# A new order and split of rounding, summing and copying work over four engines

### Which function is being tuned?

```python
# x: (4, 512, 512), ctx: (4, 512, 128)
x = x + gat_two_layers(ctx, adj=layernorm(x))   # here: one neighbour per row
def act_quant(x):     # per row
    scale = 127.0 / clip(max(abs(x)), 1e-5)
    return clip(round(x * scale), -128, 127) / scale
def weight_quant(w):  # one scale for the whole matrix
    scale = 1.0 / clip(mean(abs(w)), 1e-5)
    return clip(round(w * scale), -1, 1) / scale
def bitlinear(x, w): return einsum('bsd,fd->bsf', act_quant(x), weight_quant(w))
h = silu(bitlinear(layernorm(x), W1))           # W1: (2048, 512)
x = x + bitlinear(h, W2)                        # W2: (512, 2048)
```

### Which lines change?

The lists of four engines get another order, and items change their engine. POOL rounds W1 pieces 3, 6, 7 and W2 pieces 5, 6 (before: W1 0, 1, 3, 5, 4 and W2 3, 0, 2, 5), ACT W1 1, 0, 5, 4 and W2 4, 7, 3, 1 (before: W1 2, 6 and W2 1, 4, 6, 7), DVE W1 2 and W2 0, 2 (before: W1 7). PE takes tile 1 of h first, both in the first blocks of the first product and in turning and projecting, and turns the first half of tile 0 in the midst of the projections. Rounding h goes to ACT once, to POOL once and to DVE twice (before: ACT three times, POOL once). Tile 0 is now the one that is finished last. No computation is added or removed but a few matmuls of `keep_clock`.

```diff
--- before.py
+++ after.py
@@ -657,22 +657,18 @@
         link.add(nc.gpsimd.memset(phalf[:], 0.5))
         graph_squares()
         row_distances()
-        round_x(0)
         root(0)
-        round_piece(0, 0)
-        round_piece(0, 1)
         dequant_x(0)
+        root(1)
+        round_x(1)
         round_piece(0, 3)
-        root(1)
+        spread_factors()
         dequant_x(1)
-        round_piece(0, 5)
-        round_piece(0, 4)
-        spread_factors()
-        round_piece(1, 3)
-        round_piece(1, 0)
-        round_piece(1, 2)
+        round_piece(0, 6)
+        round_piece(0, 7)
+        round_piece(1, 5)
+        round_piece(1, 6)
         round_h(1, 0)
-        round_piece(1, 5)
 
     def tensor_program(pe):
         def proof_read():
@@ -822,49 +818,48 @@
         gat_second(1, 1)
         gat_second(1, 2)
         gat_second(1, 3)
-        keep_clock(6, bank[3])
+        keep_clock(5, bank[3])
         turn_x(0)
-        keep_clock(8, bank[3])
+        keep_clock(14, bank[3])
         weight_total(0)
         keep_clock(3, bank[3])
         proof_rows()
-        keep_clock(8, bank[3])
         turn_x(1)
-        keep_clock(1, bank[3])
+        keep_clock(7, bank[3])
+        hidden(1, 1)
+        hidden(0, 1)
         hidden(0, 0)
         hidden(1, 0)
-        hidden(1, 1)
-        hidden(0, 1)
-        hidden(0, 3)
-        proof_read()
-        keep_clock(3, bank[1])
-        hidden(1, 3)
+        keep_clock(2, bank[3])
         hidden(0, 2)
         hidden(1, 2)
-        keep_clock(3, bank[1])
+        keep_clock(5, bank[3])
+        hidden(1, 3)
+        hidden(0, 3)
         weight_total(1)
+        proof_read()
         keep_clock(14, bank[1])
+        turn_h(1, 1)
+        turn_h(1, 0)
+        turn_h(0, 1)
+        keep_clock(1, bank[1])
+        project(1, 5)
+        project(1, 6)
+        project(1, 4)
+        project(0, 4)
+        project(0, 7)
+        project(0, 6)
         turn_h(0, 0)
-        keep_clock(2, bank[1])
-        turn_h(0, 1)
-        turn_h(1, 0)
-        turn_h(1, 1)
+        project(0, 5)
+        project(1, 0)
+        project(1, 7)
+        project(1, 1)
+        project(0, 1)
+        project(0, 0)
+        project(1, 2)
+        project(1, 3)
         project(0, 2)
         project(0, 3)
-        project(1, 2)
-        project(1, 3)
-        project(0, 5)
-        project(0, 0)
-        project(0, 4)
-        project(1, 0)
-        project(1, 5)
-        project(0, 1)
-        project(0, 7)
-        project(0, 6)
-        project(1, 7)
-        project(1, 6)
-        project(1, 4)
-        project(1, 1)
 
     def scalar_program(act):
         def warm(function):
@@ -982,19 +977,18 @@
         others(0)
         others(1)
         copy_pick(0)
-        copy_pick(1)
         others(2)
         others(3)
+        norm_a()
+        norm_b0()
         norm_ctx()
-        copy_hops(0)
-        norm_a()
-        copy_hops(1)
         norm_w0()
-        norm_b0()
+        sum_piece(0, 0)
+        copy_y()
         exp_first(0)
         exp_first(1)
         exp_first(2)
-        sum_piece(0, 0)
+        sum_piece(0, 1)
         exp_first(3)
         norm_w1()
         exp_second(0)
@@ -1002,31 +996,33 @@
         sum_piece(0, 4)
         square_x(0)
         exp_second(1)
+        sum_piece(0, 5)
         sum_piece(0, 6)
-        sum_piece(0, 7)
+        square_x(1)
+        sum_piece(0, 8)
         act.wait_ge(warmed, 1)
         warm(ACT.Silu)
-        round_piece(0, 2)
-        square_x(1)
-        round_x(1)
-        round_piece(0, 6)
+        round_piece(0, 1)
+        round_piece(0, 0)
+        round_piece(0, 5)
         sum_piece(1, 1)
-        sum_piece(1, 2)
+        round_piece(0, 4)
+        silus(0, 0)
+        sum_piece(1, 0)
+        sum_piece(1, 5)
         silus(1, 0)
-        silus(0, 0)
-        sum_piece(1, 5)
-        sum_piece(1, 4)
-        sum_piece(1, 6)
+        sum_piece(1, 7)
+        sum_piece(1, 8)
+        silus(1, 1)
         silus(0, 1)
-        silus(1, 1)
+        round_piece(1, 4)
+        round_h(1, 1)
+        round_piece(1, 7)
+        copy_hT(1, 1)
+        copy_hT(0, 1)
+        round_piece(1, 3)
         round_piece(1, 1)
-        round_h(0, 0)
-        round_h(0, 1)
-        round_h(1, 1)
-        round_piece(1, 4)
-        copy_hT(0, 1)
-        round_piece(1, 6)
-        round_piece(1, 7)
+        copy_hT(0, 0)
 
     def vector_program(dve):
         link = Chain(dve, chain)
@@ -1183,10 +1179,11 @@
         nc.vector.memset(b1_plus[:], 0.0).then_inc(b_zero, 1)
         largest(0)
         largest(1)
+        copy_pick(1)
         largest(2)
         largest(3)
-        copy_y()
-        sum_piece(0, 1)
+        copy_hops(0)
+        copy_hops(1)
         elu_first(0)
         elu_first(1)
         elu_first(2)
@@ -1197,45 +1194,47 @@
         centre(0)
         largest_of_x(0)
         factor_x(0)
-        sum_piece(0, 5)
+        round_x(0)
         elu_second(1)
         add_attention(1)
-        sum_piece(0, 8)
         centre(1)
+        sum_piece(0, 7)
+        largest_of_x(1)
+        factor_x(1)
+        copy_xT(0)
         weight_scale(0)
-        largest_of_x(1)
-        copy_xT(0)
-        factor_x(1)
-        sum_piece(1, 0)
+        round_piece(0, 2)
+        proof()
+        copy_xT(1)
+        clip(0, 1)
         clip(0, 0)
-        copy_xT(1)
-        proof()
-        clip(0, 1)
-        round_piece(0, 7)
+        sum_piece(1, 2)
+        sum_piece(1, 3)
+        clip(0, 2)
+        sum_piece(1, 4)
+        hidden_max(0, 0)
         clip(0, 3)
-        sum_piece(1, 3)
+        sum_piece(1, 6)
         hidden_max(1, 0)
-        clip(0, 2)
-        hidden_max(0, 0)
-        sum_piece(1, 7)
-        sum_piece(1, 8)
         weight_scale(1)
-        hidden_max(0, 1)
-        scale_h(0)
         hidden_max(1, 1)
         scale_h(1)
-        copy_hT(0, 0)
+        hidden_max(0, 1)
+        dequant_h(1)
+        scale_h(0)
+        round_h(0, 1)
+        clip(1, 3)
+        clip(1, 4)
         dequant_h(0)
+        round_piece(1, 0)
+        clip(1, 0)
+        round_h(0, 0)
+        copy_hT(1, 0)
+        clip(1, 1)
+        round_piece(1, 2)
         clip(1, 2)
-        copy_hT(1, 0)
-        dequant_h(1)
-        clip(1, 3)
-        clip(1, 0)
-        copy_hT(1, 1)
-        clip(1, 1)
-        clip(1, 4)
+        result(1)
         result(0)
-        result(1)
 
     sync_program(nc.sync)
     gpsimd_program(nc.gpsimd)
```

### What did one profiled run look like?

One profiled execution on the slowest core, in us unless ns is written; L12 is line 12 of the kernel. 1 busy time (PEld: TensorE's weight loads), 2 busy tenths in 40 slices (PEclk: granted clock), 3 DMA queues, 4 the chain that ended last, 5 costly groups with the idle time before them and its releaser, 6 DMA issues.

```text
span 59.8 us, 833 instructions; the slowest of 8 cores (58.9 to 59.8 us)
## 1 busy us (share of the span) xinstructions
PE 50.1 (84%) x236; PEld 23.9 (40%) x240; DVE 38.3 (64%) x79; ACT 41.4 (69%) x67; POOL 35.0 (59%) x61
## 2 busy tenths in 40 slices
PE   0999999998789999994798889499996999999100
PEld 0344566476444443342334244144543574443000
DVE  3263260009999489987899598799699889325500
ACT  1818758951999399399799915999999999700000
POOL 4720039999987887630598899988299880000000
PEclk9999999999999999999999999999999999999999
DMA  0690999999989999999999998500000000000450
GB/s 0 189 300 27 227 325 326 292 319 327 315 308 367 312 353 286 315 308 345 361 290 348 353 301 281 209 11 0 0 0 0 0 5 0 16 0 11 171 174 22
DMA packets 4332, 11.66 MB, mean 195 GB/s; under 512 B 481, under 2 KB 481, under 8 KB 4322
## 3 DMA queue, kind: packets, MB, share of 16 engines
q1 hardware_dynamic: 4176, 11.28, 60.8%
q10 hardware_dynamic: 146, 0.26, 1.2%
HBM read 11.02 MB, written 0.52 MB: 193 GB/s over the span
## 4 chain that ended last, share of the span: by engine, by line
PE 43%; ACT 15%; issue 13%; POOL 12%; DVE 10%; POOLq 0%; DVEq 0%; ACTq 0%
PE bank_pair L789 12%; PE bank_pair L683 11%; PE bank_pair L726 6%; ACT hidden L963 5%; PE bank_pair L776 4%; POOL w1q L639 4%; ACT w2q L911 4%; PE bank_pair L712 3%; PE bank_pair L702 3%; POOL x_rstd L616 3%; PE bank_pair L687 3%; POOL x_absmax_ln L622 3%; ACT h_rounded L970 2%; ACT w2q L916 2%; DVE elu_exp_first L1066 1%
## 5 line engine op out<-in xcount | busy, mean ns | idle before, releaser
L683 PE MATMUL bank_pair<-clock_fill 128*128 128x512 bf16 x65 | 18.8, 418 | 1.5 <-DVE clock_fill L1182 1.4
L683 PEld LDWEIGHTS bank_pair<-clock_fill 128*128 128x128 bf16 x68 | 6.9, 107 | 8.6 <-issue 2.8
L769 PE MATMUL bank_pair<-w1q,xqT 128*128 128x512 bf16 x32 | 7.4, 378 | 1.4 <-ACT hidden L963 0.8
L1060 DVE TENSOR_REDUCE w_sums<-ff_raw 128x1 f32<-128x1024 f32 (+1 forms) x8 | 8.0, 1011 | 0.7 <-DMA ff_raw<-in_ff 0.6
L726 PE MATMUL bank_pair<-w,hT 128*128 128x512 f32 x16 | 7.1, 597 | 0.5 <-DVE hT L1067 0.5
L639 POOL TENSOR_SCALAR w1q<-ff_raw,w_scale 128x1024 int16<-128x1024 f32 x5 | 5.6, 1122 | 3.2 <-DVE w_scale L1120 3.2
L789 PE MATMUL bank_pair<-w2q,hqT 128*128 128x512 bf16 x31 | 6.9, 379 | 0.1
L572 POOL TENSOR_TENSOR hidden<-x_graph 128x2048 f32<-128x2048 f32 x1 | 3.6, 3602 | 5.1 <-DMA x_graph<-in_x 5.1
L566 POOL TENSOR_TENSOR hidden<-hidden 128x1024 f32<-128x1024 f32 (+8 forms) x9 | 6.1, 682 | 0.7
L963 ACT ACTIVATE hidden<-bank_pair,x_dequant 128x1024 f32<-128x1024 f32 x4 | 4.2, 1111 | 2.0 <-POOL x_dequant L624 2.0
L1037 DVE MAX8 top<-x_graph 128x8 f32<-128x512 f32 x4 | 2.8, 696 | 4.4 <-DMA x_graph<-in_x 4.3
(11 more groups left out here) (103 smaller groups left out, 81.5 us busy)
## 6 DMA issues: line engine op xcount, KB each, us to landing
ff_raw<-in_ff SPq DMA_DIRECT2D x14, 512.0 KB, 15.8
w<-in_w SPq DMA_DIRECT2D x5, 256.0 KB, 9.8
x_graph<-in_x SPq DMA_DIRECT2D x4, 256.0 KB, 4.3
ff_raw<-in_ff SPq DMA_DIRECT2D x4, 256.0 KB, 16.4
ctx<-in_ctxp SPq DMA_DIRECT2D x1, 266.0 KB, 6.4
out<-result SPq DMA_DIRECT2D x1, 256.0 KB, 2.8
out<-result ACTq DMA_DIRECT2D x1, 256.0 KB, 3.3
b<-in_b ACTq DMA_DIRECT2D x1, 2.0 KB
```

What stands on the lines that cost most here:

```text
L683: nc.tensor.matmul(unused, fill[:, 0:P], fill[:], start=True, stop=True)
L769: last = nc.tensor.matmul(ps_1[t][f], xqT[:, t, kc, :], w1q[:, f, kc, :], start=(kc == 0), stop=(kc == KD - 1))
L1060: nc.vector.tensor_reduce(wsums[:, i, n:n + 1], stretch(raw, i, n), AX.X, ALU.add, apply_absolute_value=True).then_inc(summed[i], 1)
```

### What were the times without the change?

| what | value |
|---|---|
| time, median of 3 runs | 61.5 us (61.22 to 61.75) |
| the profiled execution: its time | 61.24 us |
| its span on the slowest core | 59.8 us |
| spans of the 8 cores | 58.9 to 59.8 us |
| busy PE, DVE, ACT, POOL | 50.1, 38.3, 41.4, 35.0 us |
| W1 scale ready (end of the reciprocal) | 29.07 us |
| W2 scale ready (end of the reciprocal) | 42.97 us |
| last SiLU ends | 43.83 us |
| one weight piece rounded: POOL, ACT, DVE | 1.12, 1.15, 0.73 us |
| one weight piece summed: ACT, DVE | 1.04, 1.22 us |
| largest of half a tile of h (DVE) | 1.20 us |

### What was expected?

The prediction took the end to be bound by a chain from last SiLU through 32 gapless projecting matmuls to a store. Its terms, -0.3 + 0.6 - 0.5 = -0.2 us, gave 61.3 us from 61.5, range 60.2 to 62.6.

### Did it help?

Slower: a run takes 2.7% more time than it did.

The changed kernel takes 63.09 us (median of 7 runs, 62.87 to 65.9), the kernel before in the same rounds 61.26 us. The ratio is 1.0269, with a 95% interval from 1.020 to 1.0338: slower by 1.8 us in the medians, by 2.7% in the ratio. Medians in us are over all executions, ratios over those of the faster of the chip's two states alone (two of the seven of the changed kernel); five of the seven lie between 62.87 and 63.41 us. The profiled execution took 63.03 us with a span of 61.6 us.

A forecast was written before the change was run, and what follows sets the result against it.

The forecast's parts named there:

- the middle: Stretch up to the end of the last SiLU, with the first product later but mostly regained: +0.2 us.
- The first product about 1 us later: POOL handles two small chains of tile 1 and rounds W1 piece 3 first; its shorter list regains the delay.
- at about 44.0 us instead of 43.83: End of the last SiLU, from following each new list with the durations of before: +0.2 us.
- First projection at 48.4 us: Start of the projections, 48.4 us instead of 48.77: net -0.3 us, the SiLU's 0.2 included.
- The tail of 4.4 us: Last SiLU to first projection, set by ACT's two W2 roundings, one rounding of h and one copy; before, 4.94 us.
- The turning in the midst of the projections: Turning the first half of tile 0 moves into the block of projections: +0.6 us.
- The last store on SP's queue: Store at the end, 2.8 us to landing where ACT's queue took 3.3: -0.5 us.
- The other side: Last SiLU slips 0.7 us, late W2 work opens a 0.7 us projection gap: 62.7 us; slower by over 1%, chance 0.30.

### Why the prediction missed

The forecast was 61.3 us, range 60.2 to 62.6; it came to 63.09 us, slower by 2.7%.

**The step that failed** is the middle, up to the end of the last SiLU, which the prediction put at +0.2 us. It had no term for a W1 scale that comes later, and none for TensorE's clock. The end of the last SiLU went from 43.23 to 45.52 us (medians of the 8 cores), +2.3 us. On the three cores that kept full clock it was +1.1 us, and 0.8 us of that is the later scale.

**The main cause** is the new order around the W1 scale, and it costs twice. First, TensorE runs dry for 1.97 us before it turns x tile 1, because POOL rounds that tile only behind the scale and the fillers (matmuls of no result) that stood in this place went elsewhere. Behind the pause five of eight cores are granted half clock, and seven fillers at half speed stand in front of the first product; in one execution this made 1.26 us between two cores whose scale was ready at the same time. With six fillers moved into the pause, and nothing else changed, the clock stayed full and the kernel took 62.15 us instead of 63.09. Against before in its own rounds that is 0.8 us of the 1.8 by the medians and 0.4 us by the ratios (2.7% to 2.1%), so the share of the clock is known only roughly, 0.4 to 0.9 us by these readings. Second, the scale itself is 0.8 us late. With it also made as early in the list as before, the kernel took 61.39 us, 0.76 us less in the same rounds. What is left against before is 0.25 us by the medians, 0.4 us by the ratio.

**The one wait behind both the pause and the late product** is POOL's: the factor that dequantises x tile 0 (turns its rounded values back into real ones) needs the scale, and POOL sat idle for 4.03 us until it was there. The rounding of x tile 1, which does not need the scale, stands behind it in the same list. With that rounding put ahead of it, the changed kernel took 61.21 us beside 61.37 us of the kernel before. The scale was no sooner behind the attention part in that run; the first product came 3.3 us behind the scale instead of 4.7, and that made up for it.

Point by point:

- *TensorE's clock.* The prediction had no term for it. The warning was in the change itself: the new list takes the fillers away from ahead of a turning which waits for POOL. The Trainium skill, "TensorE: Matmul & The Clock Gate", section "Part 1: The HAM clock gate (the "warmup" mystery)", states that the throttled state is the default and that activity releases it, with 426.7 ns between the starts of 512-column matmuls throttled and 215.7 ns unthrottled. The trace agrees with the two spacings: on the core with half clock, the seven fillers behind the pause take 2.99 us from the first's start to the start of what follows (0.43 us each), and 14 fillers ahead of it, at full clock, 3.02 us (0.22 us each). The same page of the Trainium skill also says that the activity monitor is free-running, which would fit a pause of equal length that sent five cores down and left three at full clock; no run here tests that.
- *"The first product about 1 us later", regained by the list of POOL.* At full clock it starts 4.7 us behind the scale where before took 3.3, so 1.4 us, and 2.3 us later on the axis, as the scale is late too. Of the 1.4 us only 0.1 is left at the first SiLU (7.60 us behind the scale, before 7.51) and 0.3 at the last. So the delay was regained on the three cores with full clock, but already at the first SiLU, which before waited 2 us for a factor from POOL. On the five other cores the first SiLU starts 9.0 us behind the scale and nothing is regained.
- *Last SiLU "at about 44.0 us instead of 43.83".* Beside the clock, the start point was wrong. I laid the new lists on the times of the slowest core before. There DVE waited 0.59 us for the last piece of W1 from memory, and the scale came at 29.07 us (median of the cores 28.48). So I did not see that the new lists of ACT and DVE set the scale 2.89 us behind the centring of tile 1 on every core, where before needed 1.1 us.
- *First projection at 48.4 us.* The full-clock cores have 48.41 to 48.83 us, the others 49.5 to 49.9 us. The tail of 4.4 us from the last SiLU to the first projection, set by four items of ACT, was right in kind and came out 0.2 to 0.3 us shorter (4.18 us at full clock, 4.08 on the others): ACT's roundings start 1.04 us apart, not 1.15.
- *The turning in the midst of the projections, +0.6 us.* Right: the block of projections takes 7.1 us before and 7.6 us after (medians of the cores).
- *The last store on SP's queue, -0.5 us.* Wrong: the last store lands 3.2 us after its issue where before it took 3.3. The 0.5 us came from one core. Over the 8 cores of the kernel before, the first store (SP's queue) takes 2.8 to 3.5 us and the last (ACT's) 3.0 to 3.5; in the changed kernel the first (ACT's) takes 2.1 to 2.3 and the last (SP's) 2.9 to 3.3. The queue did not make the last one shorter. Why the first one did become shorter is open, as its queue and the distance between the stores (1.73 and 0.86 us) changed together.
- *The other side, "ACT and DVE fall behind" at 62.7 us.* Right in part, in another place. It meant the roundings that POOL gives up and a gap among the projections. There was no gap, and ACT was idle for 3.3 us in front of the first SiLU, waiting for TensorE. But ahead of the W1 scale the lists of ACT and DVE did come late, and that is the second half of the loss.

### What carries over to other kernels?

When a list is reordered, look for the item that waits for a late value and ask what stands behind it that does not need it: one such item of POOL moved took the whole loss away here (61.21 us beside 61.37). Matmuls of no result belong to a place in time, not to a total; when what they bridge gets longer or moves, they must move with it, and those left in front of real work take twice as long at half clock (0.43 instead of 0.22 us each). Where two lists end at the same value, price both before one is shortened. With ACT's last sum for the W1 scale alone moved forward, the scale came no sooner (3.04 us behind the centring instead of 2.89); with DVE's list in front of it changed too, it was ready 0.7 us sooner (28.27 instead of 28.95 us).

### What did the runs show that was not expected?

- Half clock can cost almost nothing, or not. The kernel before was also run without its eight fillers ahead of the turning of x tile 1. Every core of the profiled execution then fell to half clock, and six of the eight started the first SiLU 7.5 us behind the scale as without the change, since it waited for another engine anyway. On the two others the half clock lasted longer, and the SiLU came 1.1 to 1.2 us late. Over all runs the median rose by 0.3 us, and in six of the eleven the slowest core is one of those with the lowest mean clock (0.943 to 0.945).
- The two kernels with eight more matmuls of no result (861 instructions on the page; the changed kernel and its variants with none added have 841 to 845, where a few records can be missing) have 2.2 to 3.3 us of time less span, and all others have 1.3 to 1.6 us, the two with six fillers moved among them. So 0.8 us or more of their time is shown by no core's span. Taking eight fillers out of the kernel before made no difference of this kind (1.3 to 1.5 us). What takes this time stays open.
